# Post-norm decoder: norms applied on ScalarE, convolutions and gate read from PSUM

### What does this kernel compute?

```python
def _layernorm(x, axis=-1, eps=1e-05):
    m = jnp.mean(x, axis=axis, keepdims=True)
    v = jnp.var(x, axis=axis, keepdims=True)
    return (x - m) / jnp.sqrt(v + eps)
...
        xc = lax.conv_general_dilated(xi.transpose(0, 2, 1), conv_w[:, None, :], (1,), [(d_conv - 1, 0)], ..., feature_group_count=d_inner)
        xc = jax.nn.silu(xc.transpose(0, 2, 1) + conv_b)
...
            u_c = lax.conv_general_dilated(u.transpose(0, 2, 1), conv_w, window_strides=(1,), padding=[(d_conv - 1, 0)], ..., feature_group_count=d_inner) + conv_b[None, :, None]
            delta = jax.nn.softplus(jnp.einsum('bsd,od->bso', u, dt_proj_w) + dt_proj_b)
            gated_u = u * jax.nn.sigmoid(delta)
            def step(state, u_t):
                state = state * 0.9 + u_t * 0.1
                return (state, state)
```

### What was edited?

Every application of a norm goes from VectorE to ScalarE, as one activation with scale rs and bias -mean*rs. GpSimd makes that bias in one further tiny operation (two where four tokens' blocks are done at once). The ScalarE copy of the convolution's input is gone: VectorE reads the taps from PSUM, and the shifted taps leave out the columns that the padding filled. The gate's tanh is written over its PSUM bank, where VectorE multiplies and whence it scans. The second Mamba block's matmuls are put in another order, with two PSUM banks for the input projection in place of three. All numbers in `BESIDE_PREPARE` and `BESIDE` are others.

```diff
-        DT_BANK, OUT_BANK = (1, 2, 0, 1), (2, 0, 1, 2)
+        DT_BANK, OUT_BANK = (2, 0, 1, 2), (0, 1, 2, 0)
...
+            def project(j):
+                if j >= 2:
+                    pe.wait_ge(uc_ready.sem, uc_ready.at(b, j - 1))
+                for k in range(KD):
+                    last = PE.matmul(R[j % 2][:], w_in1[:, k, ts(j)], xrT[:, k, :], start=k == 0, stop=k == KD - 1)
+                last.then_inc(u_ps.sem, 1)
+
+            def step(j, ks):
+                for k in ks:
+                    pe.wait_ge(uc_ready.sem, uc_ready.at(b, max(k + 1, (0, 3, 4, 4)[j])))
+                    if j == 3 and k == 0:
+                        pe.wait_ge(y1_ready.sem, y1_ready.at(b, 1))
+                    last = PE.matmul(R[DT_BANK[j]][:], w_dt1[:, k, ts(j)], uc[:, k, :], start=k == 0, stop=k == J - 1)
+                if ks[-1] == J - 1:
+                    last.then_inc(v1_ps.sem, 1)
...
-                act.wait_ge(in_ps.sem, in_ps.at(b, e + 1))
-                if e < J:
-                    A.activation(xi[:, e, PAD:], G[:, (e + 2) % 4, :], ACT.Copy).then_inc(xi_ready.sem, 1)
-                else:
+                if e >= J:
+                    act.wait_ge(in_ps.sem, in_ps.at(b, e + 1))
...
+        def scalar_norm(act, b, dst, src, norm, t):
+            act.wait_ge(norm.rs_ready.sem, norm.rs_ready.at(b, norm.base + t + 1))
+            A.activation(dst[:, t, :], src[:, t, :], ACT.Identity, scale=norm.rs[:, 1, t:t + 1], bias=norm.rs[:, 2, t:t + 1]).then_inc(norm.ready.sem, 1)
...
-                A.activation(up(j)[:, PAD:], R[j % 3][:], ACT.Copy).then_inc(ui_ready.sem, 1)
...
-                A.activation(th1[:, j % 2, :], R[DT_BANK[j]][:], ACT.Tanh, bias=dt_b1[:, j:j + 1], scale=0.5).then_inc(th1_ready.sem, 1)
+                gate = R[DT_BANK[j]][:]
+                A.activation(gate, gate, ACT.Tanh, bias=dt_b1[:, j:j + 1], scale=0.5).then_inc(th1_ready.sem, 1)
...
+        def less_mean(pool, links, rs, mv, n, ready):
+            links.link(G_.tensor_tensor(rs[:, 0, :], mv[:, :, 1], eps[:, 0:n], ALU.add))
+            links.link(G_.tensor_tensor(rs[:, 1, :], rs[:, 0, :], neg_half[:, 0:n], ALU.pow))
+            pool.sem_inc(passed.sem, 1)
+            if n == 1:
+                G_.tensor_scalar(rs[:, 2, :], mv[:, :, 0], rs[:, 1, :], -1.0, ALU.mult, ALU.mult).then_inc(ready.sem, 1)
...
+        def depthwise(links, dst, src, weights, bias, done):
+
+            links.link(V.tensor_scalar(dst, src, weights[:, PAD:TAPS], bias, ALU.mult, ALU.add))
+            for tap in range(PAD):
+                late = PAD - tap
+                ins = V.scalar_tensor_tensor(dst[:, late:], src[:, 0:S - late], weights[:, tap:tap + 1], dst[:, late:], ALU.mult, ALU.add)
...
-        def norm_apply(dve, b, dst, src, norm, t):
-            dve.wait_ge(norm.rs_ready.sem, norm.rs_ready.at(b, norm.base + t + 1))
-            V.tensor_scalar(dst[:, t, :], src[:, t, :], norm.mv[:, t, 0:1], norm.rs[:, 1, t:t + 1], ALU.subtract, ALU.mult).then_inc(norm.ready.sem, 1)
...
-                links.link(V.scalar_tensor_tensor(gy[:, j, :], th1[:, j % 2, :], 3.0, uc[:, j, :], ALU.add, ALU.mult))
-                V.tensor_tensor_scan(gy[:, j, :], decay[:].to_broadcast([P, S]), gy[:, j, :], 0.0, ALU.mult, ALU.add).then_inc(y1_ready.sem, 1)
+                gate = R[DT_BANK[j]][:]
+                links.link(V.scalar_tensor_tensor(gate, gate, 3.0, uc[:, j, :], ALU.add, ALU.mult))
+                V.tensor_tensor_scan(gy[:, j, :], decay[:].to_broadcast([P, S]), gate, 0.0, ALU.mult, ALU.add).then_inc(y1_ready.sem, 1)
```

More of the change, by code:

```diff
@@ L198, in decoder @@
         ssq = sb("ssq", [P, 3, T])
-        stat_a, mv_a, rs_a = sb("stat_a", [P, T, 6]), sb("mv_a", [P, T, 2]), sb("rs_a", [P, 2, T])
+        stat_a, mv_a, rs_a = sb("stat_a", [P, T, 6]), sb("mv_a", [P, T, 2]), sb("rs_a", [P, 3, T])
         x1 = sb("x1", [P, T, D])
@@ L206, in decoder @@
         work = sb("work", [P, WORK])
-        stat_r, mv_r, rs_r = sb("stat_r", [P, T, 6]), sb("mv_r", [P, T, 2]), sb("rs_r", [P, 2, T])
+        stat_r, mv_r, rs_r = sb("stat_r", [P, T, 6]), sb("mv_r", [P, T, 2]), sb("rs_r", [P, 3, T])
         sc = sb("sc", [P, 8, T])
@@ L272, in decoder @@
         round_done = signal("round_done", 5)
-        a_v, a_a, a_g = signal("a_vector_link", 31), signal("a_scalar_link", 2), signal("a_gpsimd_link", 6)
-        r_v, r_g = signal("r_vector_link", 109), signal("r_gpsimd_link", 32)
+        a_v, a_a, a_g = signal("a_vector_link", 30), signal("a_scalar_link", 2), signal("a_gpsimd_link", 12)
+        r_v, r_g = signal("r_vector_link", 108), signal("r_gpsimd_link", 52)
         ld_x, ld_win, ld_res, st_bc = signal("ld_x", 16), signal("ld_win", 16), signal("ld_res", 16), signal("st_bc", 16)
@@ L280, in decoder @@
         xT_ps, xT_ready = signal("xT_ps", KD), signal("xT_ready", KD)
[L281 removed]
+        in_ps, zth_ready, zs_ready = signal("in_ps", 2 * J), signal("zth_ready", J), signal("zs_ready", J)
         conv_ready, xth_ready, xc_ready = signal("conv_ready", J), signal("xth_ready", J), signal("xc_ready", J)
@@ L316, in decoder @@
         xln_ready = signal("xln_ready", T + 1)
-        u_ps, ui_ready, uc_ready, v1_ps, th1_ready, y1_ready, out1_ps, m_sum = (
-            signal(n, J) for n in ("u_ps", "ui_ready", "uc_ready", "v1_ps", "th1_ready", "y1_ready", "out1_ps", "m_sum"))
+        u_ps, uc_ready, v1_ps, th1_ready, y1_ready, out1_ps, m_sum = (
+            signal(n, J) for n in ("u_ps", "uc_ready", "v1_ps", "th1_ready", "y1_ready", "out1_ps", "m_sum"))
         V, A, G_, PE = nc.vector, nc.scalar, nc.gpsimd, nc.tensor
@@ L323, in ts @@
             return slice(t * n, (t + 1) * n)
[L325 to L328, removed]
+        BESIDE_PREPARE = (4, 3, 12, 12, 0, 38, 20, 37)
+        BESIDE = (0, 0, 0, 5, 2, 0, 4, 1, 1, 1, 1, 1, 2, 2, 1, 0, 1, 1, 3, 0, 5, 0, 0, 1, 1, 0, 0, 0, 1, 1, 0, 2, 0, 0,
+                  0, 0, 1, 4, 4, 2, 0, 0, 1, 0, 1, 5, 1, 0, 3, 1, 3, 1, 3, 2, 2, 0, 1, 0, 0, 4, 1, 2, 0, 1, 1, 1, 1, 2,
+                  3, 0, 1, 0, 1, 1, 1, 2, 1, 0, 2, 3, 1, 2, 2, 0, 2, 0, 0, 0, 0, 2, 0, 0, 3, 2, 3, 3, 2, 0, 3, 1)
         PREPARE = len(TERN) + 2
@@ L362, in tensor_a @@
                 if e >= J:
-                    pe.wait_ge(xi_ready.sem, xi_ready.at(b, e - J + 1))
+                    pe.wait_ge(conv_ready.sem, conv_ready.at(b, e - J + 1))
                 for k in range(KD):
@@ L532, in tensor_mamba @@
             pe.wait_ge(tr_ready.sem, tr_ready.at(b))
[L533 to L557, removed]
+            project(0)
+            yield
+            project(1)
+            yield
+            step(0, (0,))
+            yield
+            project(2)
+            yield
+            step(0, (1,))
+            yield
+            project(3)
+            yield
+            step(0, (2,))
+            step(1, (0,))
+            yield
+            step(1, (1, 2))
+            yield
+            step(0, (3,))
+            step(1, (3,))
+            yield
+            step(2, (0, 1))
+            yield
+            step(2, (2, 3))
+            yield
+            step(3, (0, 1))
+            yield
+            step(3, (2, 3))
+            yield
             for t in range(3):
-                pe.wait_ge(th1_ready.sem, th1_ready.at(b, t + 2))
+                pe.wait_ge(y1_ready.sem, y1_ready.at(b, t + 2))
                 for k in range(KD):
@@ L747, in scalar_a @@
                 yield
-            for _ in range(TAIL):
+            for _ in range(TAIL - 1):
                 yield
-            yield from scalar_attention(act, b, at0)
+            act.wait_ge(rs_a_ready.sem, rs_a_ready.at(b))
+            for t in range(T):
+                last = A.activation(x1[:, t, :], x1[:, t, :], ACT.Identity, scale=rs_a[:, 1, t:t + 1], bias=rs_a[:, 2, t:t + 1])
+            last.then_inc(x1_ready.sem, 1)
+            yield
+            yield from scalar_attention(act, b, at0, x1, ln_at0)
         def scalar_decay(act, b, s, i):
@@ L763, in scalar_transpose, with scalar_attention @@
                 A.activation(dst[:, k, :], banks[k][:], ACT.Copy).then_inc(ready.sem, 1)
-        def scalar_attention(act, b, at):
+        def scalar_attention(act, b, at, dst, norm):
             n, W = at.n, at.W
@@ L812, in scalar_attention @@
                 if u >= 5 and u % 2 == 1:
+                    t = (u - 5) // 2
+                    if t >= 1:
+                        scalar_norm(act, b, dst, at.res, norm, t - 1)
+                    if t >= 2 and n == 1:
+                        scalar_norm(act, b, xln, xcur, ln_in, t - 2)
                     yield
+            scalar_norm(act, b, dst, at.res, norm, T - 1)
             yield
+        def scalar_norm(act, b, dst, src, norm, t):
+            act.wait_ge(norm.rs_ready.sem, norm.rs_ready.at(b, norm.base + t + 1))
+            A.activation(dst[:, t, :], src[:, t, :], ACT.Identity, scale=norm.rs[:, 1, t:t + 1], bias=norm.rs[:, 2, t:t + 1]).then_inc(norm.ready.sem, 1)
         def scalar_mamba(act, b):
@@ L818, in scalar_mamba @@
```

(83 more changed lines are left out.)

13 lines of the change are left out of this document (removed).

### What does the profiler show before the change?

How to read it: one execution, slowest core, us unless ns; L and a number is a source line. 1 busy time by engine, 2 the same in 40 slices (tenths; PEclk the granted TensorE clock), 3 DMA queues, 4 the chain that set the end, 5 groups by cost and what they waited for, 6 DMA issues and landing times.

```text
span 1506.7 us, 13014 instructions
## 1 busy us (share of the span) xinstructions
PE 1022.1 (68%) x3595; PEld 551.9 (37%) x3610; DVE 1187.4 (79%) x1832; ACT 592.1 (39%) x866; POOL 553.3 (37%) x465
## 2 busy tenths in 40 slices
PE   5245678646877887546877887455778887359853
PEld 2112235313434545222434545222344555135622
DVE  3599974779999888679999978579999979446456
ACT  2743312374233236374234237265224327241214
POOL 0254640015265446005255446005255446000046
PEclk9567789877889998787989998777899999559855
DMA  9302100130030000130030000230030000000000
GB/s 322 128 28 61 51 18 1 45 114 0 0 112 0 18 1 1 61 114 0 0 112 0 18 1 1 61 113 1 0 92 21 1 18 1 18 0 0 1 1 14
DMA packets 39444, 58.41 MB, mean 39 GB/s; under 512 B 8499, under 2 KB 19829, under 8 KB 39365
## 3 DMA queue, kind: packets, MB, share of 16 engines
q1 hardware_dynamic: 34260, 51.73, 11.1%
q10 hardware_dynamic: 5104, 5.77, 1.2%
HBM read 55.13 MB, written 2.36 MB: 38 GB/s over the span
## 4 chain that ended last, share of the span: by engine, by line
issue 30%; DVE 26%; PE 17%; POOL 16%; ACT 6%; DMA 3%; POOLq 1%; DVEq 1%; SPq 0%; ACTq 0%
DVE G L1145 8%; POOL ring L947 6%; PE Y L406 4%; POOL work L1006 2%; DVE xc L1176 2%; DVE work L1276 2%; DVE xc L1109 2%; POOL work L1007 1%; POOL rs_r L900 1%; DMA bc<-bc_rows 1%; PE R L598 1%; DMA out<-xcur 1%; DVE delta L1128 1%; POOL yacc L952 1%; DVE sh L1304 1%
## 5 line engine op out<-in xcount | busy, mean ns | idle before, releaser
L947 POOL TENSOR_TENSOR ring<-bc,u 128x1024 f32<-128x1024 f32 x128 | 306.0, 2392 | 251.7 <-DVE G L1145 248.3
L406 PE MATMUL Y<-xc,ident 128*128 128x512 f32 x512 | 296.2, 709 | 138.2 <-DVE yacc L1183 79.0
L758 ACT ACTIVATE G<-delta,a_neg 128x512 f32<-128x512 f32 x256 | 169.7, 684 | 359.4 <-DVE xc L1176 359.4
L1145 DVE TENSOR_TENSOR_SCAN G<-G,ring 128x512 f32<-128x512 f32 x256 | 299.2, 1213 | 4.2 <-ACT G L758 4.2
L406 PEld LDWEIGHTS Y<-xc,ident 128*128 128x128 f32 x512 | 104.2, 222 | 278.5 <-issue 127.1
L899 POOL TENSOR_TENSOR rs_r<-mv_r,eps 128x1 f32<-128x1 f32 x80 | 20.4, 255 | 402.8 <-DVE mv_r L1258 402.8
L1176 DVE TENSOR_TENSOR xc<-G,bc 128x1024 f32<-128x1024 f32 x128 | 155.9, 1218 | 6.0 <-PE Y L406 3.9
L624 PE MATMUL R<-ident_h,work 128*128 128x128 bf16 x256 | 26.8, 268 | 81.1 <-ACT work L847 80.5
L365 PE MATMUL G<-bc 128*128 128x512 f32 x128 | 65.7, 662 | 3.2 <-ACT bc L703 2.4
L1334 DVE SCALAR_TENSOR_TENSOR work<-work,R 128x512 f32<-128x512 f32 x32 | 21.9, 685 | 53.0 <-ACT work L858 53.0
L598 PE MATMUL R<-gate_q,work 128*128 128x512 bf16 x56 | 23.2, 491 | 55.8 <-DVE work L1335 53.6
(11 more groups left out here) (230 smaller groups left out, 2225.1 us busy)
## 6 DMA issues: line engine op xcount, KB each, us to landing
bc<-bc_rows SPq DMA_DIRECT2D x64, 512.0 KB, 6.3
bc<-in0T_in ACTq DMA_DIRECT2D x3, 1024.0 KB, 8.2
yacc<-x_in ACTq DMA_DIRECT2D x4, 512.0 KB, 4.2
work<-w_in SPq DMA_DIRECT2D x2, 1024.0 KB, 8.3
delta<-x_in SPq DMA_DIRECT2D x4, 512.0 KB, 3.7
out<-xcur SPq DMA_DIRECT2D x4, 512.0 KB, 4.9
bc<-in0T_in SPq DMA_DIRECT2D x1, 1024.0 KB, 6.6
work<-gate_in SPq DMA_DIRECT2D x1, 1024.0 KB, 8.6
```

Source lines behind the costliest of these rows:

```text
L406: last = PE.matmul(Y[:], ident[:], prod[:, s % 2, i, :], start=at == 0 and i == 0, stop=at == 3 and i == 1)
L758: A.activation(G[:, s % 2 * 2 + i, :], delta[:, j, :], ACT.Exp, scale=a_neg[:, j, n:n + 1]).then_inc(da_ready.sem, 1)
L947: G_.tensor_tensor(ring[:, s % 2, :, :], bc[:, slot:slot + 2, 0, :], u[:, j:j + 1, :].to_broadcast([P, 2, S]), ALU.mult).then_inc(dbu_read ...
L1145: last = V.tensor_tensor_scan(bank, bank, ring[:, s % 2, i, :], 0.0, ALU.mult, ALU.add)
```

### How long did it take before?

| what | before |
|---|---|
| time, median of 3 (lowest to highest) | 1513.47 us (1502.26 to 1513.71) |
| the profiled execution, time and span | 1508.56 us, 1506.7 us |
| VectorE (DVE) busy | 1187.4 us, 79% |
| TensorE (PE) busy | 1022.1 us, 68% |
| ScalarE (ACT) busy | 592.1 us, 39% |
| GpSimd (POOL) busy | 553.3 us, 37% |
| mean granted clock of TensorE | 0.825 |
| the other 48 norm applications (line 1262 twice, line 1089) | 6.4 + 6.2 + 6.7 us |
| first taps of the convolutions (lines 1274, 1107; 16 each) | 851 ns, 544 ns |
| other taps (lines 1276, 1109; 48 each) | 874 ns, 752 ns |
| VectorE operations of the same size with one input in PSUM (line 1343) | 741 ns |

### What was predicted before the run?

VectorE was taken to set the pace in the rounds where phases A and R run side by side. The sum was 1513 - 46 + 7, about 1474 us; stated was 1472 us, between 1430 and 1508 us.

### Did it help?

Faster: a run takes 1.0% less time than it did.

| | before | after |
|---|---|---|
| median (lowest to highest), 4 runs each | 1508.65 us (1502.26 to 1513.71) | 1496.48 us (1488.28 to 1500.30) |
| ratio, 95% interval | | 0.990 (0.9870 to 0.9931) |
| profiled execution: span, VectorE (DVE) busy | 1506.7 us, 1187.4 us | 1494.4 us, 1115.1 us |
| round 1 | 270.3 us | 266.2 us |
| rounds 2, 3, 4 (phases A and R side by side) | 343.0, 343.2, 338.7 us | 336.6, 338.2, 337.8 us |

The change is faster by 1.0%; 2.7% was forecast. A round is cut here 1 us after VectorE begins to quantise the tokens, its first work after the engines have waited for each other.

A forecast was written before the change was run, and what follows sets the result against it.

The forecast's parts named there:

- I count 60% of it as time: Shared rounds: of about 76 us taken off VectorE, 46 us shorten the run; waits for other engines fill part.
- 53 us of norm applications: Norms moved off VectorE: 63 us in all, about 10 us of it in the last stage not counted.
- 18 us of the gate's scan: Gate's scan over a PSUM bank: the twelve beside phase A lose 1.5 us each from 2.74 us.
- 5 us of taps: Convolution taps read from PSUM: about 741 ns in place of 874, saving some 5 us of VectorE.
- The second Mamba block's new order I take as even: Reordered matmuls of the second Mamba block: assumed neither to gain nor to lose time.
- The hand-over cost: GpSimd's third tiny operation and one more hand-over at block ends: some 24 places at 0.3 us, about 7 us added.
- The rival: ScalarE stops at late biases, 112 times half a microsecond, giving 1530 us; slower by over 1% had chance 0.11.

### Why was the prediction right in direction and wrong in size?

**The main cause.** The gain is VectorE's freed time, and it is small because most of that time came back as waits of VectorE itself. In the three shared rounds (2 to 4, where phase A of one sequence runs beside phase R of the one before) VectorE was busy 62.0 us less after the change and idle 49.7 us more, and the rounds got 12.3 us shorter. Two runs show both halves. When operations of the norms' size were put on VectorE in the changed kernel, with the order and all hand-overs kept, VectorE was busy 47.9 us more in these rounds, 37.2 us of that fell into its waits, and the rounds grew by 10.6 us, to 1023.2 us against 1024.9 before the change; the kernel took 1512.45 us, a ratio of 1.0022 to the kernel before, and the gain was gone. And the whole change with the old numbers in `BESIDE_PREPARE` and `BESIDE` took as long as the kernel before (ratio 0.9999), though VectorE was busy 60.6 us less there: 58.0 us were new waits. Each engine works a fixed list in order, with phase A's steps laid between phase R's. What VectorE saves before a hand-over is time only if the engine at the other end is ready earlier too, or if other steps stand there.

**The step that failed: "I count 60% of it as time".** The prediction freed 76 us of VectorE in the shared rounds and counted 46 us of them as time. It argued from VectorE's busy share of about 86%, and no row stood behind the 60%. A busy share says nothing of what the other engines do in the moment that is freed. Measured, the price was 10.6 of 47.9 us, 22%, when VectorE alone was loaded again; for the change as a whole 12.3 of 62 us, a fifth; with the old places nothing for either part of the change alone, 38.5 us of norms (ratio 1.0012) or 21.4 us of taps, gate and Mamba order (ratio 1.0011). One run shows that the old places do not swallow every freed us: in the kernel before, with all hand-overs kept, applying each norm to only 32 of its 256 columns took 12.8 us off VectorE in the whole run and the time fell by some 5 us (ratio 0.9966).

**The sum of the work removed was nearly right.** Forecast were 53 us of norm applications, 18 us of the gate's scan and 5 us of taps in the shared rounds. The groups of these rounds show 49.9 us of norms gone (some 3 us of the 53 lay in round 1), the scan down from 32.9 to 14.7 us (18.2), the taps from 77.9 to 73.2 (4.7). About 73 us by groups became 62 us by engine. Operations of VectorE that follow each other overlap at their ends in the profile; each group counts its operations in full, the engine's busy time counts the overlap once. The lengths of all operations in these rounds add up to 939.5 us before and 867.9 us after, 71.6 us less, and the overlap fell from 60.4 to 50.9 us. The forecast's terms give 1513 - 46 + 7 = 1474 us, 2 us over the 1472 us that it states.

**What the prediction passed over: the new places.** These are the numbers in `BESIDE` that say how many steps of phase A go in front of each step of phase R; it does not mention that they change. By themselves, in the old code, they cost 1.4% (1533.06 us). Their first four put three steps of phase R ahead of the first of phase A, where there was one, and VectorE then waits 9.9 us in each round at the first convolution's first tap, 29.5 us in all against 2.2 us. With only these four numbers put back, the changed kernel took 1485.19 us (ratio 0.9841). That is 9 to 11 us of the missing gain, not 29: the wait for the first feed-forward's tanh, which stands ahead of the tap, took 17.6 us of it. On the other side, the new places serve the new code: without them it gains nothing.

**"The second Mamba block's new order I take as even"** was wrong at the old places. The 18 us of the gate's scan lie inside this block, and with taps, gate and Mamba order changed alone VectorE met TensorE's products there instead: waits of 12.0 and 6.4 us that were not in the list before. At the new places, with the whole change, neither is in the list.

**The hand-over cost is not measured as a whole.** Some 7 us were forecast, for 24 ends of blocks at 0.3 us each. Four of them lie in the last stage, where phase R runs by itself. That stage took 211.5 us before and 215.6 us after, at the same mean granted clock of 0.68. With the norms put back on VectorE in the changed kernel it took 213.1 us, again at 0.68: by this the norms' move cost 2.5 us there, about twice its share of the forecast, and the rest of the change 1.6 us. Single executions at other clocks blur this: the whole change with the old places, whose last stage has the same code as that after, took 211.6 us there at 0.70. The rival, that ScalarE stopping for late biases would eat the gain and end at 1530 us, did not come: ScalarE did wait 64.1 us in front of one group of 64 norms, yet the changed kernel with equal work put back on VectorE was level with the one that has the norms on VectorE (1512.45 and 1513.28 us).

**What stays open.** How much of the remaining waits another fit of the places could fill was not tried beyond the four numbers. At the old places it is not separated how much of the new waits is freed time and how much is made by the new hand-overs and the new order of matmuls; why the two come out so nearly equal is shown in where the waits stand, not derived.

### What carries over to other kernels?

In a program of several engines with fixed lists, price the work taken off the busiest engine by what waits at the next hand-over, not by its busy share; here an engine that was 86% busy gave back about a fifth of the freed time, and with the old order of steps nothing. When work moves between engines, time the new order of the lists and the new code apart, since either may hide the other. After such a change look at the starts of the rounds first: the order of the first few steps was worth about 10 us.

### What was not expected of the hardware?

VectorE's norm application cost more by what GpSimd did than by its size. The first line is the kernel before (256 columns), the second the one whose norms leave out all but 32 columns; the numbers after the count are the shortest, median and longest in ns over the run.

```profile
L1262 DVE TENSOR_SCALAR xcur<-work,mv_r,rs_r x64: 380/411/2428, 340.8 to 1502.9; 128x256 f32<-128x256 f32 x64
```

```profile
L1264 DVE TENSOR_SCALAR xcur<-work,mv_r,rs_r x64: 268/300/2299, 341.5 to 1493.1; 128x32 f32<-128x32 f32 x64
```

An eighth of the columns took off about 110 ns, and the longest stayed near 2.3 us, about the length of one of GpSimd's 2392 ns products. In the kernel before 13 of the 64 took 0.88 us or more, and each of these ended 0.15 us after an operation of GpSimd; the longest began 0.07 us after one of 2.35 us:

```profile
1490.06 2.43 DVE L1262 TENSOR_SCALAR xcur<-work,mv_r,rs_r 128x256 f32<-128x256 f32 x1
...
1489.99 2.35 POOL L1007 TENSOR_TENSOR work<-work,ln_b 128x1024 f32<-128x1024 f32 x1
```

The gate's scan from two SBUF operands showed the same. Its mean beside phase A, (37.8 - 4.9) / 12 = 2.74 us, is of two kinds: nine of the twelve took about 3.24 us, each begun 0.54 us into one of GpSimd's products, and three took 1.22 us, as by itself. Once one operand lay in PSUM all sixteen took 1.22 us, the six beside such a product too.

```profile
L1288 DVE TENSOR_TENSOR_SCAN work<-decay,work x16: 1224/3241/3248, 389.8 to 1380.0; 128x512 f32<-128x512 f32 x16
```

```profile
L1305 DVE TENSOR_TENSOR_SCAN work<-decay,R x16: 1221/1221/1221, 389.6 to 1363.9; 128x512 f32<-128x512 f32 x16
```

The Trainium skill, page "SBUF — State Buffer", section "Who interferes with whom", says that VectorE and GpSimd share a pair of SBUF ports, that `tensor_scalar` can enter a two-port mode in which it competes for the pair, the later of the two engines being blocked until the first has ended, and that a VectorE instruction with two SBUF inputs competes with a GpSimd instruction that reads SBUF. These traces agree: 2428 ns at the longest against 380 ns at the shortest for one and the same operation, and 3.24 against 1.22 us for the scan.

ScalarE's activation of 128x256 elements depends on its operands. These are groups of the kernel after in the shared rounds: the norm with a scale and a bias per partition, a copy with a scale per partition, and a square that also sums; then two copies of 512 columns from PSUM, with and without a scale per partition:

```profile
L840 ACT ACTIVATE xcur<-work,rs_r 128x256 f32<-128x256 f32 x48 | 28.3, 590 | 38.2 <-POOL rs_r L993 38.0
...
L703 ACT ACTIVATE bc<-yacc,ssq 128x256 f32<-128x256 f32 x12 | 5.1, 496 | 4.2 <-POOL ssq L930 4.2
L698 ACT ACTIVATE bc<-yacc 128x256 f32<-128x256 f32 x12 | 4.8, 403 | 0.0
...
L708 ACT ACTIVATE bc<-G,cols 128x512 f32<-128x512 f32 x6 | 4.1, 687 | 4.1 <-PE G L350 4.1
L779 ACT ACTIVATE bc<-G 128x512 f32<-128x512 f32 x6 | 3.3, 594 | 3.6 <-PE G L412 3.6
```

403, 496 and 590 ns: some 95 ns more for each operand per partition. The functions differ in these three; in the two copies of 512 columns the function is the same, and the scale per partition alone adds 93 ns (594 to 687 ns).
